# Four graph layers in one kernel: column halves hold two sets of nodes, and all Chebyshev weights are applied to x at once

**Trace summary.** The page is one execution under the profiler, slowest core; times in us unless marked ns, Lnnn a source line. Parts: engine busy times, 40 slices in busy tenths (PEclk is TensorE's granted clock), DMA queues, the critical chain, the costliest instruction groups (busy, mean ns, idle before and its releaser), DMA issues.

```text
span 1618.6 us, 19966 instructions
## 1 busy us (share of the span) xinstructions
PE 1560.8 (96%) x8361; PEld 682.9 (42%) x8361; DVE 445.7 (28%) x583; ACT 274.6 (17%) x546; POOL 95.0 (6%) x103
## 2 busy tenths in 40 slices
PE   7899999999999988999999899999999999999698
PEld 4555555555555554333333333333333343333232
DVE  5485444444444335111111110001000031111211
ACT  2233343333433443000000000000000010000000
POOL 3200000000000028100000000000000000000000
PEclk9999999999999999999999999999999999999899
DMA  9699999999999999999788768887668737837997
GB/s 328 235 373 375 378 372 368 375 373 370 372 358 332 322 408 394 367 408 384 315 344 338 314 252 286 287 301 295 260 268 339 321 128 297 309 142 302 419 404 320
DMA packets 102858, 531.43 MB, mean 328 GB/s; under 512 B 19164, under 2 KB 19204, under 8 KB 55044
## 3 DMA queue, kind: packets, MB, share of 16 engines
q1 hardware_dynamic: 96068, 528.83, 84.9%
q10 hardware_dynamic: 6720, 1.58, 0.4%
HBM read 424.20 MB, written 106.17 MB: 328 GB/s over the span
## 4 chain that ended last, share of the span: by engine, by line
PE 82%; DMA 11%; ACT 2%; DVE 2%; issue 1%; POOL 1%; SPq 0%; ACTq 0%; DVEq 0%
PE turned L427 33%; PE acc L427 27%; DMA adj_t<-staged 9%; PE t_acc L439 8%; PE turned L453 8%; PE t_acc L574 2%; ACT staged L631 2%; DMA out_dram<-sq 1%; PE t_acc L594 1%; PE acc L476 1%; PE t_rows L584 1%; PE t_acc L576 1%; DMA raw<-in_adj_dram 1%; POOL rstd L922 0%; PE t_rows L490 0%
## 5 line engine op out<-in xcount | busy, mean ns | idle before, releaser
L631 ACT ACTIVATE staged<-turned 128x512 f32<-128x512 f32 x400 | 204.3, 614 | 303.5 <-PE turned L453 199.9
L754 DVE TENSOR_REDUCE deg_part<-raw 128x3072 f32 (+2 forms) x70 | 222.7, 3192 | 0.0
L453 PE MATMUL turned<-ident,raw 128*128 128x128 f32 x1600 | 206.8, 281 | 8.4 <-ACT staged L631 7.7
L453 PEld LDWEIGHTS turned<-ident,raw 128*128 128x128 f32 x1600 | 171.7, 141 | 62.3 <-issue 35.8
L439 PE MATMUL t_acc<-raw,E 128*64 128x384 f32 (+1 forms) x1120 | 188.2, 479 | 3.2 <-DMA raw<-in_adj_dram 3.2
L427 PE MATMUL acc<-staged,t_cur 128*64 128x512 f32 x800 | 189.3, 607 | 1.2 <-ACT t_cur L665 1.2
L427 PE MATMUL turned<-over_last,F 128*64 128x512 f32 x776 | 183.4, 600 | 0.0
L427 PE MATMUL turned<-over_last,E 128*64 128x512 f32 x752 | 177.0, 595 | 0.0
L922 POOL TENSOR_TENSOR rstd<-rstd,minus_half 128x4 f32<-128x4 f32 x50 | 51.7, 1035 | 1368.7 <-DVE rstd L743 1368.6
L439 PEld LDWEIGHTS t_acc<-raw,E 128*64 128x64 f32 x1120 | 80.0, 139 | 111.0 <-issue 86.7
L711 ACT ACTIVATE part<-turned 128x512 f32<-128x512 f32 x40 | 23.9, 597 | 549.9 <-PE turned L427 531.8
(11 more groups left out here) (120 smaller groups left out, 933.1 us busy)
## 6 DMA issues: line engine op xcount, KB each, us to landing
over_last<-adj_t SPq DMA_DIRECT2D x201, 1024.0 KB, 9.6
raw<-in_adj_dram SPq DMA_DIRECT2D x60, 1536.0 KB, 10.4
adj_t<-staged SPq DMA_DIRECT2D x60, 1536.0 KB, 13.2
staged<-adj_t SPq DMA_DIRECT2D x60, 1024.0 KB, 9.9
over_wide<-adj_t SPq DMA_DIRECT2D x42, 1024.0 KB, 10.1
raw<-in_adj_dram SPq DMA_DIRECT2D x10, 1024.0 KB, 9.3
adj_t<-staged SPq DMA_DIRECT2D x10, 1024.0 KB, 7.8
out_dram<-sq ACTq DMA_DIRECT2D x10, 128.0 KB, 15.0
```

Source lines behind the costliest of these rows:

```text
L453: last = nc.tensor.transpose(bank[:, a * P:(a + 1) * P], raw_of(g, m)[:, a, c * P:(c + 1) * P], ident[:, :])
L631: nc.scalar.activation(staged_of(m)[:, c * B:(c + 1) * B], turned[(m * chunks(g) + c) % TURN_BANKS][:, :], ACT.Copy).then_inc(chunk_copied, 1)
L754: nc.vector.tensor_reduce(out, raw_of(g, m), AX.X, ALU.add).then_inc(deg_summed, 1)
```

**Timings so far.**

| what | value |
|---|---|
| time, median of 3 runs | 1615.52 us (1612.44 to 1619.65) |
| the profiled execution: its own time | 1620.43 us |
| the profiled execution: its span | 1618.6 us |
| PE busy (TensorE matmul) | 1560.8 us, 96% |
| VectorE, ScalarE, GpSimd busy | 445.7, 274.6, 95.0 us |
| DMA | 531.43 MB, mean 328 GB/s |
| tile loads from adj_t in the passes | 303 of 1 MB (201 + 60 + 42) |

**Task.**

```
ln(v) = relu((v - mean) / sqrt(var + 1e-5))         # over 64 features
h = ln(x); e = (par * (diag * h) @ W) + h           # W of users or of items
x = x + layernorm(adj @ (adj.T @ e)) * gamma + beta + h      # layer 0
h = ln(x); x = x + adj @ h                                   # layer 1
h = ln(x); T0 = h; T1 = adj @ T0                             # layer 2
T2 = 2 adj @ T1 - T0; T3 = 2 adj @ T2 - T1
x = x + T0 @ w0 + T1 @ w1 + T2 @ w2 + T3 @ w3 + bias
h = ln(x)                                                    # layer 3
x = x + relu(dis * ((adj + I) @ (dis * (h @ W3 + b3))))      # dis = degree ** -0.5
```

**Patch.** Tiles are now 1024 nodes wide and two chunks deep (1024x256, again 1 MB and four matmuls, again 100 to a pass). Each chunk's features are multiplied with the 512 nodes of one half and then with those of the other, and the two column halves of the bank hold two sets of 512 nodes. A block of rows has 1024 nodes, so a pass has 5 row ends, not 10, and each is turned back by four plain transposes. Layer 2 is computed from the highest coefficient down: when x of layer 2 is there, its products with all four weights are made at once (C2 and C1 keep those of w2 and w1 - w3, E that of w3), and the passes only multiply by adj and add. The first stage works in units of 6 turned chunks that come from two row blocks, with three staging buffers, four banks for turned blocks, three units turned early instead of two, and its loop is written out. The plan has other READY and LAG, and the duals of a pass's last row are put off so that they fill the steps until the next pass can start.

```diff
-TURN_BANKS = 3
-TURN_EARLY = {7: 0, 9: 1}
+TURN_BANKS = 4
+TURN_EARLY = {3: 0, 5: 1, 8: 2}
-STAGED = 2
-EARLY_SLOTS = 2
-LATE_SLOTS = 3
+STAGED = 3
+EARLY_SLOTS = 1
+LATE_SLOTS = 4
 SLOTS = EARLY_SLOTS + NB + LATE_SLOTS
-LAG = 7
-WEIGH = [5, None, None, 4, None]
-READY = [5, 3, 3, 7, None]
+LAG = [7, 7, 7, 12]
+NORM, MAKE, WEIGH = 3, 4, 5
+READY = [9, 3, 3, 8, None]
...
+            lingers = p + 1 < PASSES and READY[p] + PER_ROW - 1 <= LAG[p]
...
+                cols[m] = sorted((k for k in range(COLS) if k not in covered[p, m]),
+                                 key=lambda k: (lingers and m != order[-1] and k // PER_ROW == m, k // PER_ROW in done,
+                                                done.index(k // PER_ROW) if k // PER_ROW in done else 0, k))
...
+                    dual = p + 1 < PASSES and fed <= step + LAG[p]
+                    if dual and m == order[-1]:
+                        fed = max(fed, end + READY[p] - left)
...
-        adj_t = nc.dram_tensor("adj_t", (NB, P, NG, CHUNKS * B), F32, kind="Internal").ap()
+        adj_t = nc.dram_tensor("adj_t", (ROWS, P, NT * PAIR), F32, kind="Internal").ap()
...
-            def multiply(v, tile, bank, start, stop, count=SUB):
-
-                for i in range(count):
-                    half = slice((i % 2) * D, (i % 2 + 1) * D)
-                    last = nc.tensor.matmul(bank[half, :], v[:, i, :], tile[:, i, :],
-                                            start=start and i < 2, stop=stop and i >= count - 2)
+            def multiply(v, t, tile, count, bank, start, stop):
+
+                for c in range(count):
+                    for h in range(2):
+                        last = nc.tensor.matmul(bank[h * D:(h + 1) * D, :], v[:, t + c, :],
+                                                tile[:, (2 * c + h) * B:(2 * c + h + 1) * B],
+                                                start=start and c == 0, stop=stop and c == count - 1)
                 return last
...
                     for a in range(SUB):
-                        turned_y = y_sb[r % 2][:, a * P:(a + 1) * P]
-                        if p in (1, 2, 3):
-                            last = nc.tensor.matmul(y_wide[:, a, :], turned_y, fold_weigh[:, p - 1, :], start=True, stop=True)
-                        else:
-                            last = nc.tensor.transpose(y_wide[:, a, :], turned_y, ident[:, :])
+                        last = nc.tensor.transpose(y_rows_bank[:, a * P:(a + 1) * P], y_sb[r % 2][:, a * P:(a + 1) * P],
+                                                   ident[:, :])
...
+                for batch in range(2):
+                    for r in plan.row_at(s, WEIGH + 1 + batch, 0):
...
+                        for i in range(2):
+                            for odd in range(2):
+                                rows = slice(odd * D, (odd + 1) * D)
+                                nodes = slice((2 * batch + i) * P, (2 * batch + i + 1) * P)
+                                last = nc.tensor.matmul(weigh_bank[odd][:, i * 4 * D:(i + 1) * 4 * D], feat_t[rows, nodes],
+                                                        w0123[rows, :, :].rearrange("p w d -> p (w d)"), start=True, stop=True)
...
                     elif p == 1:
...
+                        c = C2[:, of_pair(m), :]
+                        dve.wait_ge(weigh_saved, 4 * ROWS)
+                        stt(c, y_node, 2.0, c, ALU.mult, ALU.add).then_inc(rows_ready, 1)
+                        stt(x, y_node, -2.0, x, ALU.mult, ALU.add).then_inc(y_read, 1)
...
                     elif p == 2:
...
+                        c = C1[:, of_pair(m), :]
+                        stt(c, y_node, 2.0, c, ALU.mult, ALU.add).then_inc(rows_ready, 1)
```

More of the change, by code:

```diff
@@ L18 @@
 NT = N // P
+ROWS = NB // 2
+CH = 2 * SUB
+PAIR = 2 * B
+COLS = NT // 2
+PER_ROW = CH // 2
 CHUNKS = 6
@@ new lines, in __init__ @@
+            for m in order:
+                left = len(cols[m])
+                for k in cols[m]:
+                    while ready[p, k // PER_ROW] > len(self.step_tile):
+                        self.step_tile.append(None)
+                    step, n = len(self.step_tile), len(self.tiles)
+                    end = step + left - 1
+                    fed = 1 << 30
+                    if p + 1 < PASSES and k // PER_ROW != m:
+                        fed = ready.get((p + 1, k // PER_ROW), fed)
+                    elif p + 1 < PASSES and m != order[-1] and left <= PER_ROW:
+                        fed = end + READY[p]
+                    dual = p + 1 < PASSES and fed <= step + LAG[p]
+                    if dual and m == order[-1]:
+                        fed = max(fed, end + READY[p] - left)
+                    self.step_tile.append(n)
+                    self.tiles.append((p, m, k, dual))
+                    self.first_own.setdefault((p, m), n)
+                    self.last_own[p, m] = n
+                    if dual:
+                        covered[p + 1, m].add(k)
+                        self.duals_in.setdefault(max(step, fed), []).append(n)
+                    left -= 1
+                self.row_no[p, m] = len(self.rows)
+                self.end_step[p, m] = step
+                self.ended[step] = len(self.rows)
+                self.rows.append((p, m))
+                if READY[p] is not None:
+                    ready[p + 1, m] = step + READY[p]
@@ L134, in __init__ @@
[L134 to L145, removed]
+        saves = sorted((max(s, self.end_step[p - 1, m]) + 2, p, m) for (p, m), s in last_dual_step.items())
@@ new lines, in __init__ @@
+        self.part_rows = [(p, m) for _, p, m in saves]
+        self.part_no = {row: i for i, row in enumerate(self.part_rows)}
+        self.parts_in = {}
+        for s, p, m in saves:
+            self.parts_in.setdefault(s, []).append((p, m))
+        free = {b: (0, None) for b in range(OPEN_BANKS)}
+        self.bank, self.bank_before = {}, {}
+        for group, s in sorted(first_step.items(), key=lambda x: (x[1], x[0][0] == "dual")):
+            kind, p, m = group
+            b = min(free, key=lambda b: free[b][0])
+            self.bank[group], self.bank_before[group] = b, free[b][1]
+            if kind == "own":
+                until = self.end_step[p, m] + 1
+            else:
+                until = max(last_dual_step[p, m], self.end_step[p - 1, m]) + 2
+            assert free[b][0] <= s, (group, s, free)
+            free[b] = (until, group)
@@ L147, in used_no, with row_at @@
     def used_no(self, n):
         return self.dual_no.get(n, self.own_no[n])
[L151 to L157, removed]
+    def row_at(self, step, delay, *passes):
+        r = self.ended.get(step - delay)
+        return [] if r is None or self.rows[r][0] not in passes else [r]
@@ L212, in gnn_stack @@
[L212 to L218, removed]
+        h_acc = h_flat[:, :].rearrange("p (m n) -> p m n", m=ROWS)
+        R0 = h_flat[:, :].rearrange("p (t d) -> p t d", d=D)
@@ new lines, in gnn_stack @@
+        ego_t = [cen[0][:, i * SUB:(i + 1) * SUB, :].rearrange("p a d -> p (a d)") for i in range(2)]
+        S = [cen[1][:, i * SUB:(i + 1) * SUB, :] for i in range(2)]
+        diag_rows = t_t[0:NT, 0:P]
+        over_last = [sb(f"over_last{j}", [P, TILE_WORDS]) for j in range(NB)]
+        over_wide = [sb(f"over_wide{j}", [P, TILE_WORDS]) for j in range(EARLY_SLOTS)]
+        R = sb("R", [P, NT, D])
+        C12 = sb("C12", [P, 2, NT, D])
+        feat_t = sb("feat_t", [P, B])
+        part = sb("part", [P, ROWS, B])
@@ L281, in gnn_stack, with features_no, mult_no, read_no @@
         x_v = x_d.rearrange("(t p) d -> p t d", p=P)
[L282 to L286, removed]
-        LN_START = [("start", m) for m in range(NB)]
-        LN_H = [x for i in range(NB + 3) for x in ((("h", i),) if i < NB else ()) + ((("x", i - 3),) if i >= 3 else ())]
-        LN_PASS = [(p, m) for p, m in plan.rows if p in (0, 3)]
+        out_v = out_d.rearrange("(m a p) d -> p m a d", a=CH, p=P)
+        FEATURES = [R, E, C2, C1, R]
+        UNITS = 2 * ROWS
+        END_V = 2 * ROWS + 6
+        LN_START = [("start", m) for m in range(NB)]
+        LN_H = []
+        for v in range(END_V + 1):
+            if v % 2 == 1 and 0 <= v - 3 < 2 * ROWS:
+                LN_H.append(("h", (v - 3) // 2))
+            if v % 2 == 1 and 0 <= v - 7 < 2 * ROWS:
+                LN_H.append(("x", (v - 7) // 2))
+        LN_PASS = [(p, m) for p, m in plan.rows if p in WEIGHED]
         LN_NO = {x: i for i, x in enumerate(LN_START + LN_H + LN_PASS)}
         CENTRED_NO = {x: i for i, x in enumerate([x for x in LN_START + LN_H + LN_PASS if x[0] != "h"])}
-        def features_made(r, j):
-            return NB + plan.made_no[r, j]
+        Y_READ_NO = {}
+        for r, (p, m) in enumerate(plan.rows):
+            if p != 2:
+                Y_READ_NO[r] = len(Y_READ_NO) + 1
+        def features_no(p, m):
+            return m + 1 if p == 0 else ROWS + plan.row_no[p - 1, m] + 1
+        def mult_no(r, batch=0):
```

(179 more changed lines are left out.)

652 lines of the change are left out of this document (277 added, 375 removed).

**Effect.** Faster: a run takes 4.0% less time than it did.

The changed kernel takes 1553.2 us (median of 4 runs, 1550.44 to 1554.13), the kernel before 1616.4 us beside it: ratio 0.9601, 95% interval 0.9582 to 0.9619. That is 63 us less; 52 had been forecast.

A forecast was written before the change was run, and what follows sets the result against it. PE was taken to bound most of the span, with the DMA also full in the first stage and alone the limit near the end; 31 + 6 + 10 + 5 = 52 us off 1615.5 gave 1563 us, 8 times in 10 between 1540 and 1592.

The forecast's parts named there:

- Row ends counted at 31 us less: In the passes: 30 folding ends (34.8 us) and 20 plain ones (14.0 us) become 25 plain ends (17.5 us), 31 us less.
- the turning of features at 6: Turning features for the weights costs 6.5 us for ten ends; twenty become ten, 6 us less.
- No gain counted in the weights: The weights (22.0 us) become 40 matmuls of 256 columns and 20 of 128, 15 to 25 us: no gain.
- 10 us counted at the end: Last pass loads 44 tiles, not some 54: 26 us less DMA where PE idles about 20 us; 10 us taken.
- the way to end slower: 36 pass-0 steps without duals wait for loads (24 us), four pass changes stall 10 us each: 1627 us; slower 0.07.
- 5 us counted in the first stage: First stage: earlier turning, a third staging buffer and smaller products bring only 5 us, since the DMA is full.

**Why the prediction was right in its direction and range, and where its steps failed.**

The forecast was 1563 us (1540 to 1592), from PE being the limit in the passes; 1553.2 us was measured.

**The main cause** is PE time taken out of the row ends of the passes. Counted from the start of one group of PE instructions to the start of the next, row ends take 19.9 us in place of 54.9 us (35 us of the 66 us that the passes lost), and the turning and weighing of features 21.9 in place of 32.0 us (10 us). Two runs show that most or all of such time counts. The kernel before, given a place of its own for each block of output rows, was 24.8 us faster with 25.7 us of PE time taken out of its row ends (half of their rows and the fold with the weights left out). With 25.3 us put into those of the changed kernel, its passes took 24.2 us more in the profiled execution, and the whole kernel 17 to 20 us more by ratios and medians. The rest of the 66 us is 16 us less idle time of PE (10 us less in the last pass, 11 less at the changes of pass, 5 more for loads in pass 0) and 6 us of products that ran with fewer breaks and at the full clock.

**Luck in the total:** it lies in the range partly by luck. The sum left out 11 us at the changes of pass and 5 in the weights, and it had 5 us in the first stage that did not come. That stage could have given 45 us, which would have put the time at 1510 us, below the range; an order of transfers that the sum didn't look at took them away.

**Row ends counted at 31 us less, the turning of features at 6:** right; 35 and 5.5 us, counted in the same way.

**No gain counted in the weights:** mis-sized. Priced at 15 to 25 us against 22.0, they take 16.1 us against 20.6, again from start to start. The products of layer 2's x with all four weights come in pairs, one on rows 0 to 63 of the array and one on rows 64 to 127 (features of odd and even chunks), and the timeline shows both of a pair started within 0.01 us, a pair of records every 0.21 us: 40 matmuls of 256 columns in 10.6 us. The Trainium skill, "TensorEngine Tiling (Array Packing)", section "When to Use Tiling", gives "2× row tiling" for a contract dimension of 64. The trace agrees: both matmuls of a pair run together.

**10 us counted at the end, for 10 fewer loads in the last pass:** right in its mechanism, loads being the limit of the last pass; its size lies at or above what was measured. The last pass loads 44 tiles, not 53, and 16 loads more in it cost 6 to 12 us, so 9 fewer are worth 3 to 7 us; PE's idle time in the whole last pass fell by 10, from 17.0 to 7.0 us. The reading behind it needs a correction. The 15 us that PE idled between 1520 and 1580 us in the kernel before, at a DMA share of 1.02, were waits for VectorE, itself held by output stores, and none for tile loads. With those stores out of its way the kernel before was only 2.7 us faster (1616.0 against 1618.7, ratio 0.9967 to 1.0003), as 11.4 us of waits for loads took their place. So the largest wait was not the limit; the loads behind it were.

**Left out of the sum: the change from pass to pass.** Before, PE waited 12 us at these places (4.2 us at the start of pass 0, 5.5 at pass 1, 2.2 at pass 3); after, 1.2 us. The prediction had these changes only as the way to end slower, with a stall of 10 us at each of four in spite of the put-off duals. Without these duals some would have stalled: with the duals of a pass's last row not put off, PE waited over 6 us at two changes, and the changed kernel took 20.4 us more. The put-off duals cover the way through VectorE, ScalarE and GpSimd from a finished row to its features. The other part of that slower way, 24 us of waits for loads in the steps of pass 0 that have no dual, was 5.2 us in the trace, at most 0.56 us on each of ten tiles, the first of them 56 us after the passes began. That the tiles already on the chip covered the rest was not tested.

**5 us counted in the first stage, on the ground that the DMA is full there:** the step that failed. The stage's end moved by 0.1 us, and it was not held by its bytes: the DMA share from 120 to 620 us fell from 0.99 to 0.91, and PE waited 27.9 us for reloads of raw (the next columns of adj), nearly all of it once a group, where a store was queued between the last two reloads. With the two reloads issued first the whole kernel took 1510.0 us, 43 us less than the changed one, and the stage 581.1 us, at 380 GB/s in place of 353. So the rest of the change was worth 45 us in the first stage too, and its new order of reloads gave all of it back. By the times at which the units start, 6 of these 45 us lie ahead of the first unit, 18 in the first five groups (a group takes 81.4 us with the reloads first, 85.0 in the kernel before; a unit without waits 8.08 us, 8.2 to 8.5 before), 8 in the sixth, and 12 in the last group and the end of the layer. The DMA share of 0.99 in the kernel before was no sign that the bytes set the pace: the same bytes of a group went through in 4% less time at a share of 0.98 to 0.99. Behind each wait the clock was halved, and the products there cost 15 us on top of the 27 us of waits.

The Trainium skill, "DMA: Bandwidth & Descriptors", section "Queues, rings and completion order", says that on each DMA engine the descriptors of a queue are consumed in ring order. The trace agrees: of a reload, a store and a reload issued within 1.4 us, the first landed after 10.0 us, the store 3.7 us later, and the second reload 3.8 us after that, 16.2 us after its issue.

What stays open: which parts of the change brought the 45 us of the first stage (four banks for turned blocks, three staging buffers, units from two row blocks, shorter preparation). None of them was undone alone.

**What to carry to other kernels.**

Where PE is busy all the time, count what it does between its main products: most of the time taken out there comes off. A wait seen in the trace can be worth far less than its length, if another limit stands behind it, so take it away alone before it is put into a sum. A DMA share near 1 beside a PE that is busy nearly all the time does not say which of the two is the limit. Where one queue carries reloads that the engine needs next and stores that are needed later, issue the reloads first, and after a regrouping look at which reload the next turn of the loop waits for.

**What was not expected of the hardware.**

Short waits cost more than their own length: six waits of 4.2 to 4.7 us, one at each turn from a group of the first stage to the next, brought six stretches of 3.4 to 6.8 us at half the granted clock, 34 us in all, partly while PE still stood. With the two reloads issued first the mean granted clock of the stage is 1.00, not 0.97, and its products for the sums over raw take 184.9 us, not 200.3.

Reads alone ran at 420 GB/s (DMA share 1.02) in the last pass; in the first stage, with as many bytes stored as read, the full DMA engines moved 364 GB/s in the kernel before, and 388 GB/s with the reloads first (both with a share of 0.99, 150 to 590 us). So as many bytes moved at different rates though the engines were equally busy. The two kernels differ in the order of the transfers, in the layout of adj_t and in how fast PE asks for the next block; which of these does it is open.
